# Four depthwise and pointwise layers on 8 cores: 32x64 tiles that feed two row blocks or two output groups

### What does this kernel compute?

```python
y = jax.nn.relu(x)
y = lax.conv_general_dilated(y, dw_kernel, window_strides=(1, 1), padding='SAME',
                             dimension_numbers=DN, feature_group_count=C)   # depthwise 3x3, C = 96
y = y + dw_bias
y = lax.conv_general_dilated(y, pw_kernel, window_strides=(1, 1), padding='SAME', dimension_numbers=DN)  # 1x1, 96 to 96
y = y + pw_bias
inv = gamma * lax.rsqrt(moving_var + 0.001)
y = y * inv + (beta - moving_mean * inv)
```

### Which lines change?

- A partition quadrant no longer holds one band for all groups: `HOME` gives each quarter of each of the three slots of `img` a (group, band) pair. Slots 0 and 1 hold groups 0 and 1, bands (0, 2) and (1, 3); slot 2 holds group 2, all four bands. The host packs inputs, weights and outputs so.
- Blocks of two rows are now rows q and q+4 of a strip (`row_pair`), and ScalarE writes them back so.
- In the dw phases a 32x64 tile (weights of two taps side by side) sends one pair of rows to two neighbouring blocks, beside two 32x32 tiles for the other two blocks. A phase has 72 matmuls (80 at the start of a layer) where it had 112, not counting split ones at the halo row.
- In the pw phases for output groups 0 and 1 a 32x64 tile gives both groups of one band (24 matmuls a phase); the third phase keeps 48 tiles of 32x32.
- VectorE adds three taps to the centre one (two at the start of a layer); where its rows meet the halo row, a further one-row instruction takes it. The depthwise bias moves from the copy to `z` into the centre tap.
- Copies between bands take three DMAs each where they took one, zeroing the halo takes two memsets for one, and `scale` is spread by two matmuls.

The diff without the packing on the host, the DMAs, the memsets and the spreading of `scale`:

```diff
@@ -24,10 +24,22 @@
 PARTITIONS = BANDS * GROUP
 
 
+QUADS = 4
+
+
+HOME = [[(q % 2, q // 2 * 2) for q in range(QUADS)],
+        [(q % 2, q // 2 * 2 + 1) for q in range(QUADS)],
+        [(2, q) for q in range(QUADS)]]
+
 HALO_ROW = [None, "below", "above", "below"]
-VECTOR_TAPS = [[4, 3, 5]] * LAYERS
-TENSOR_TAPS = [[t for t in range(TAPS) if t not in VECTOR_TAPS[l]] for l in range(LAYERS)]
-OWN = len(TENSOR_TAPS[0])
+
+
+CENTRE = (1, 1)
+SUMMED_FIRST = [(0, 1), (2, 1)]
+SUMMED = [(0, 1), (2, 1), (0, 2)]
+TENSOR_TAPS = [(2, 0), (1, 0), (0, 0), (2, 2), (1, 2), (0, 2)]
+OWN = len(TENSOR_TAPS)
+TAP_ORDER = [CENTRE, (0, 1), (2, 1)] + TENSOR_TAPS
 SCALAR_RELU = (2,)
 
 PAIRS = LAYERS * GROUPS
...
@@ -120,21 +132,24 @@
         def in_halo(l, row):
             return (row == BAND and HALO_ROW[l] == "below") or (row == -1 and HALO_ROW[l] == "above")
 
+        def image(part, g, dx):
+            if dx < 2:
+                return img[part, g, 0:SLOTS * PITCH].rearrange("p (r w) -> p r w", w=PITCH)[:, :, dx:dx + W]
+            return img[part, g, 1:SLOTS * PITCH + 1].rearrange("p (r w) -> p r w", w=PITCH)[:, :, 1:1 + W]
+
         def window(part, l, g, row, rows, dx):
-
             slot = slot_in(l, row)
-            whole = img[part, g, 0:SLOTS * PITCH].rearrange("p (r w) -> p r w", w=PITCH)
-            if dx < 2:
-                return whole[:, slot:slot + rows, dx:dx + W]
-            shifted = img[part, g, 1:SLOTS * PITCH + 1].rearrange("p (r w) -> p r w", w=PITCH)
-            return shifted[:, slot:slot + rows, 1:1 + W]
+            return image(part, g, dx)[:, slot:slot + rows, :]
+
+        def row_pair(part, l, g, row, dx):
+            slot = slot_in(l, row)
+            return image(part, g, dx)[:, slot:slot + SUBS + 1:SUBS, :]
 
         def flat_rows(g, slot, rows):
             return img[:, g, slot * PITCH + 1:(slot + rows) * PITCH + 1]
 
-        def tap_weight(l, g, k):
-
-            n = TAPS_AT + (l * GROUPS + g) * TAPS + k
+        def tap_weight(l, g, tap):
+            n = TAPS_AT + (l * GROUPS + g) * TAPS + TAP_ORDER.index(tap)
             return small[:, n:n + 1]
 
         def column(kind, l, g):
...
@@ -264,65 +291,95 @@
                 else:
                     pe.wait_ge(out_written, GROUPS * t + g + 1)
 
+            def tile(m, t, g, q, block, blocks, tap, start=False, stop=False):
+
+                l, n = layer(t), strip(t)
+                dy, dx = tap
+                at = TENSOR_TAPS.index(tap)
+                row = ROWS * n + block + dy - 1
+                part = slice(q * GROUP, (q + 1) * GROUP)
+                to = ps[m % 2][block * GROUP:(block + blocks) * GROUP, q, 0:BLK]
+                weights = diag[part, g, at:at + blocks, :].rearrange("p k o -> p (k o)")
+                if not any(in_halo(l, row + r * SUBS) for r in range(SUB_ROWS)):
+                    nc.tensor.matmul(to, weights, row_pair(part, l, g, row, dx), start=start, stop=stop)
+                    return
+                for r in range(SUB_ROWS):
+                    y = row + r * SUBS
+                    src = halo[part, g, dx:dx + W] if in_halo(l, y) else window(part, l, g, y, 1, dx)[:, 0, :]
+                    nc.tensor.matmul(to[:, r * W:(r + 1) * W], weights, src, start=(start and r == 0), stop=stop)
+
+            def merge(m, t, g, q, block, stop):
+                part = slice(q * GROUP, (q + 1) * GROUP)
+                return nc.tensor.matmul(ps[m % 2][block * GROUP:(block + 1) * GROUP, q, 0:BLK], ident[part, :],
+                                        zv[part, (GROUPS * t + g) % ZV_SLOTS, block:block + SUBS + 1:SUBS, :],
+                                        start=False, stop=stop)
+
             def depthwise(m, t, g):
-                l, n = layer(t), strip(t)
+                l = layer(t)
                 input_ready(pe, t, g)
                 if t == 0 and g == 0:
                     pe.wait_ge(borders_ready, 1)
                 if starts_layer(t):
                     pe.wait_ge(diag_ready, GROUPS * l + g + 1)
                     if l > 0:
-                        pe.wait_ge(near_copied, 16 * l)
+                        pe.wait_ge(near_copied, 16 * GROUPS * l)
                     if l > 1:
-                        pe.wait_ge(halo_zeroed, l - 1)
+                        pe.wait_ge(halo_zeroed, 2 * (l - 1))
                 if ends_layer(t) and l > 0:
-                    pe.wait_ge(far_copied, 16 * l)
+                    pe.wait_ge(far_copied, 16 * GROUPS * l)
                 bank_free(m)
-                for k, tap in enumerate(TENSOR_TAPS[l]):
-                    dy, dx = tap // K, tap % K
-                    for s in range(SUBS):
-                        row = ROWS * n + SUB_ROWS * s + dy - 1
-                        split = any(in_halo(l, row + r) for r in range(SUB_ROWS))
+                first = starts_layer(t)
+                for a in (0, 2):
+                    c = 2 - a
+                    for b in range(BANDS):
+                        tile(m, t, g, b, a, 2, (1, 0), start=(a == 0))
+                        tile(m, t, g, b, c, 1, (0, 0), start=(a == 0))
+                        tile(m, t, g, b, c + 1, 1, (2, 0), start=(a == 0))
+                for a in (0, 2):
+                    c = 2 - a
+                    for b in range(BANDS):
+                        tile(m, t, g, b, a, 2, (2, 0))
+                        tile(m, t, g, b, c, 1, (0, 2) if first else (1, 2))
+                        tile(m, t, g, b, c + 1, 1, (2, 2))
+                if first:
+                    for a in (0, 2):
                         for b in range(BANDS):
-                            part = slice(b * GROUP, (b + 1) * GROUP)
-                            to = ps[m % 2][s * GROUP:(s + 1) * GROUP, b, 0:BLK]
-                            if not split:
-                                nc.tensor.matmul(to, diag[part, g, k, :], window(part, l, g, row, SUB_ROWS, dx),
-                                                 start=(k == 0), stop=False)
-                                continue
-                            for r in range(SUB_ROWS):
-                                src = halo[part, g, dx:dx + W] if in_halo(l, row + r) else \
-                                    window(part, l, g, row + r, 1, dx)[:, 0, :]
-                                nc.tensor.matmul(to[:, r * W:(r + 1) * W], diag[part, g, k, :], src,
-                                                 start=(k == 0 and r == 0), stop=False)
-
-                q = GROUPS * t + g
-                pe.wait_ge(zv_ready, q + 1)
-                for s in range(SUBS):
+                            tile(m, t, g, b, a, 2, (1, 2))
+                pe.wait_ge(zv_ready, GROUPS * t + g + 1)
+                for a in (0, 2):
+                    c = 2 - a
                     for b in range(BANDS):
-                        part = slice(b * GROUP, (b + 1) * GROUP)
-                        last = nc.tensor.matmul(ps[m % 2][s * GROUP:(s + 1) * GROUP, b, 0:BLK], ident[part, :],
-                                                zv[part, q % ZV_SLOTS, SUB_ROWS * s:SUB_ROWS * (s + 1), :],
-                                                start=False, stop=True)
+                        tile(m, t, g, b, a, 2, (2, 2), stop=(a == 2))
+                        merge(m, t, g, b, c, stop=(a == 2))
+                        last = merge(m, t, g, b, c + 1, stop=(a == 2))
                 last.then_inc(dw_done, 1)
+
+            def z_of(t, k, part, b):
+
+                slot = 2 if k == 2 else b % 2
+                return z[part, (GROUPS * t + slot) % Z_SLOTS, HOME[slot].index((k, b)), :]
 
             def pointwise(m, t, o):
                 pe.wait_ge(z_ready, GROUPS * (t + 1))
                 bank_free(m)
-                for g in range(GROUPS):
-                    for b in range(BANDS):
+                for k in range(GROUPS):
+                    for b in range(BANDS) if o == 2 else range(o, BANDS, 2):
                         for s in range(SUBS):
                             part = slice(s * GROUP, (s + 1) * GROUP)
-                            last = nc.tensor.matmul(ps[m % 2][b * GROUP:(b + 1) * GROUP, s, 0:BLK],
-                                                    pw_bn[part, layer(t), g, o * GROUP:(o + 1) * GROUP],
-                                                    z[part, (GROUPS * t + g) % Z_SLOTS, b, :],
-                                                    start=(g == 0), stop=(g == GROUPS - 1))
+                            if o == 2:
+                                to, outs = slice(b * GROUP, (b + 1) * GROUP), slice(2 * GROUP, 3 * GROUP)
+                            else:
+                                to, outs = slice((b - o) * GROUP, (b - o + 2) * GROUP), slice(0, 2 * GROUP)
+                            last = nc.tensor.matmul(ps[m % 2][to, s, 0:BLK], pw_bn[part, layer(t), k, outs],
+                                                    z_of(t, k, part, b), start=(k == 0), stop=(k == GROUPS - 1))
                 last.then_inc(pw_done, 1)
 
```

(135 more changed lines are left out.)

### What does the profiler show before the change?

The page is one execution under the profiler, slowest core; times in us unless marked ns, Lnnn a source line. Parts: engine busy times, 40 slices in busy tenths (PEclk is TensorE's granted clock), DMA queues, the critical chain, the costliest instruction groups (busy, mean ns, idle before and its releaser), DMA issues.

```text
span 870.7 us, 55101 instructions; the slowest of 8 cores (865.3 to 870.7 us)
## 1 busy us (share of the span) xinstructions
PE 813.2 (93%) x27098; PEld 584.5 (67%) x27098; DVE 369.2 (42%) x197; ACT 447.4 (51%) x261; POOL 12.2 (1%) x21
## 2 busy tenths in 40 slices
PE   2778999999999999999999999999999999989986
PEld 0435778678787777667667877878966666556553
DVE  3842644443075434453066334533146344335310
ACT  2524665565365545564365455655464555446443
POOL 1000000000000000000000000000100000000000
PEclk9889999999999999999999999999999999999999
DMA  8992000000000000000000000000000330330233
GB/s 260 317 322 75 4 5 5 5 5 5 4 16 13 8 5 5 4 5 5 4 16 4 16 5 5 5 5 5 5 16 4 132 130 5 132 130 23 112 131 130
DMA packets 8186, 45.17 MB, mean 52 GB/s; under 512 B 608, under 2 KB 2464, under 8 KB 7584
## 3 DMA queue, kind: packets, MB, share of 16 engines
q1 hardware_dynamic: 7680, 40.95, 13.4%
q10 hardware_dynamic: 288, 0.70, 0.3%
HBM read 20.74 MB, written 19.35 MB: 46 GB/s over the span
## 4 chain that ended last, share of the span: by engine, by line
PE 92%; issue 3%; DMA 2%; ACT 2%; DVE 0%; SPq 0%; DVEq 0%; ACTq 0%
PE ps L290 54%; PE ps L316 27%; PE ps L304 9%; DMA img<-x_dram 2%; PE ps L296 1%; ACT z L370 1%; DVE zv L464 0%; ACT img L384 0%; ACT zv L361 0%; ACT img L352 0%; SPq L192 0%; DVEq L456 0%; ACTq L376 0%
## 5 line engine op out<-in xcount | busy, mean ns | idle before, releaser
L290 PE MATMUL ps<-img,diag 32*32 32x448 f32 x15912 | 553.3, 550 | 24.5 <-issue 21.2
L464 DVE SCALAR_TENSOR_TENSOR zv<-img,small,zv 128x1792 f32<-128x1792 f32 x168 | 349.5, 2084 | 447.0 <-ACT zv L361 444.0
L290 PEld LDWEIGHTS ps<-img,diag 32*32 32x32 f32 x15912 | 350.3, 103 | 154.9 <-issue 70.0
L370 ACT ACTIVATE z<-ps,small 128x1792 f32<-128x1792 f32 x84 | 147.5, 1755 | 329.9 <-PE ps L304 329.9
L316 PE MATMUL ps<-z,pw_bn 32*32 32x448 f32 x8064 | 262.8, 550 | 11.1 <-ACT z L370 7.4
L316 PEld LDWEIGHTS ps<-z,pw_bn 32*32 32x32 f32 x8064 | 171.6, 103 | 83.8 <-issue 32.9
L384 ACT ACTIVATE img<-ps,bias 128x1792 f32<-128x1792 f32 x84 | 147.3, 1754 | 68.3 <-PE ps L316 68.2
L304 PE MATMUL ps<-zv,small 32*32 32x448 f32 x2688 | 154.0, 545 | 1.8 <-DVE zv L464 1.2
L361 ACT ACTIVATE zv<-img,small 128x1792 f32<-128x1792 f32 x84 | 149.3, 1779 | 0.3
L304 PEld LDWEIGHTS ps<-zv,small 32*32 32x32 f32 x2688 | 64.8, 103 | 23.6 <-issue 9.3
L296 PE MATMUL ps<-img,diag 32*32 32x224 f32 x216 | 24.7, 354 | 0.0
(11 more groups left out here) (19 smaller groups left out, 8.1 us busy)
## 6 DMA issues: line engine op xcount, KB each, us to landing
out_dram<-img SPq DMA_DIRECT2D x21, 900.0 KB, 4.6
img<-x_dram SPq DMA_DIRECT2D x6, 2700.0 KB, 43.6
img<-x_dram SPq DMA_DIRECT2D x3, 1125.0 KB, 13.9
halo<-img SPq DMA_DIRECT2D x3, 252.0 KB, 2.9
img<-img SPq DMA_DIRECT2D x3, 252.0 KB, 3.6
pw_bn<-pw_dram ACTq DMA_DIRECT2D x1, 576.0 KB, 14.1
small<-small_dram ACTq DMA_DIRECT2D x1, 106.0 KB, 8.7
```

The source lines that it names most:

```text
L290: nc.tensor.matmul(to, diag[part, g, k, :], window(part, l, g, row, SUB_ROWS, dx), start=(k == 0), stop=False)
L370: nc.scalar.activation(z[:, q % Z_SLOTS, :, :], ps[m % 2][:, :, 0:BLK], ACT.Identity, bias=column(DW_BIAS, layer(t), g)).then_inc(z_ready, 1)
L464: nc.vector.scalar_tensor_tensor(out=zv[:, q % ZV_SLOTS, :, :], in0=window(slice(0, PARTITIONS), l, g, ROWS * n + dy - 1, ROWS, dx), scala ...
```

### How long did it take before?

| | |
|---|---|
| time, median of 2 runs | 882.88 us (874.94 and 890.82) |
| the profiled execution: its time | 872.53 us |
| its span, slowest core | 870.7 us (all cores 865.3 to 870.7 us, granted clock 0.987 to 0.994) |
| PE busy | 813.2 us (93%), 27,098 matmul records |
| PE weight loads busy | 584.5 us (67%), 27,098 records |
| ACT busy | 447.4 us (51%) |
| DVE busy | 369.2 us (42%) |
| POOL busy | 12.2 us (1%) |
| the chain that ended last | PE 92%, issue 3%, DMA 2%, ACT 2% |

### What happened to the run time?

Run time went up by 688.7%.

The changed kernel takes 6,896.05 us (median of 11 runs, 6,895.14 to 6,908.81), the kernel before 890.04 us beside it (10 runs, 873.58 to 918.41). The ratio is 7.887, 95% interval 7.877 to 7.897; it goes by the undisturbed runs, which for the kernel before are those near 874 us. The changed kernel is slower.

What follows compares the result with a forecast made beforehand. The prediction took TensorE's number of passes to bound the kernel. Passes of 603 us, 113 us of loading, layer starts and tail, and 28 us of waits summed to 744 us; it forecast 740 us, range 670 to 850 us.

Steps and rivals of the forecast that it cites:

- The rounds of twelve matmuls fall to the columns' 392 ns: Rounds with 12 or 8 instructions, 24 of 27 a strip: each pass takes 392 ns for its columns instead of 451 ns.
- The sum: Whole kernel: 603 us of TensorE passes, 113 us of loading, layer starts and tail, 28 us of waits; 744 us.
- The rival: Mixed tile widths: the array empties at each change, eight steps of about 550 ns a round pass; above 4,000 us; slower 0.13.
- 113 us of loading, layer starts and tail: Time outside the matmul passes: what 758 us of passes left in the kernel before, kept unchanged for the new one.
- The number of passes bounds TensorE: Matmuls on TensorE: passes at 28.2 ns each, not columns, set the time; 26,880 passes make 758 us before the change.
- the sum's 451 ns: The three narrow pointwise rounds of a strip: each round pass keeps 451 ns, sixteen tiles at 28.2 ns.
- 28 us for waits of the pointwise phases on ScalarE: Shortened pointwise phases: 1 us added a strip because ScalarE must finish before the third phase's bank is free.
- VectorE's third sum stays off the path: Third sum on VectorE: adds 150 us to 369 us busy, yet stays beneath TensorE with little slack.

### Why was the prediction wrong?

It forecast 740 us and a faster kernel; the kernel takes 6,896 us. The main cause: in the dw phases a 32x64 tile stands between pairs of 32x32 tiles, and at every change of width the whole array finishes before the next tile, or even its weights, may start. With the very same instructions in another order, all wide tiles of a phase ahead of all narrow ones, the kernel took 842.69 us.

- **The rounds of twelve matmuls fall to the columns' 392 ns: the step that failed.** The sum gave a mixed round the overlap that the trace shows for rounds of one width. It had no row of a mixed round. Such a round took eight steps for its two passes, 8 x 1.655 = 13.2 us, where the sum had 2 x 0.392 = 0.78 us. Splitting each wide tile into two narrow ones in the same order brought 855.13 us, so four neighbours on one quadrant, the pairs of rows and VectorE's third sum were not the reason. Giving each wide tile the narrow ones of another quadrant as neighbours left 6,938.36 us, so it is not only the quadrant that empties. With the wide tiles first, the two changes of width in a phase cost no more than about 0.2 us each (an estimate: 5.46 us for the phase at a clock of 1.00 against 5.06 us for its passes), so the loss is that of the overlap, not the emptying itself.
- **The rival, an array that empties at each change, over 4,000 us: the right mechanism, given too small a chance (0.13 for slower in all).** Eight steps a round is what the timeline shows; the rival had 550 ns for a step of one pass, and a step of both passes is 0.89 us at a clock of 1.00, 0.445 us a pass. The Trainium skill's page "TensorEngine Tiling (Array Packing)", section "Key Properties", says that a change of tiling mode drains TensorE; the trace agrees, with 1.40 to 1.45 us without any weight load ahead of each change. With nothing in the traces against that rule, a change that makes 4,032 such steps should have had the rival as its likeliest case.
- **The clock: missing from the prediction.** The rival was priced at the clock of the kernel before (mean 0.99). With one or two tiles at a time the granted clock fell to 0.50, the lower level of 1.2 GHz, 0.544 in the mean. Around the pointwise phases from 585.19 to 594.41 us of the changed kernel it read 0.50 at 586 to 588 us, 1.00 at 592 to 594 us, with 84 passes in 2 us, and again 0.50 at 600 to 602 us, with 4 passes. In the kernel with half the changes a step takes 0.89 us at 1.00 (1.665 us at 0.50); 4,032 of those, 218 us of pointwise phases (28 x 7.79) and 113 us of loading, layer starts and tail (what the prediction took from the kernel before) would be an estimated 3,920 us. The other 3,000 us or so come with the clock, by this estimate. One run of the kernel with half the changes gave 3,260.0 us on a core at 0.635 and 2,617.1 us on one at 0.813. The Trainium skill's page "TensorE: Matmul & The Clock Gate", section "What's actually happening", says that a clock gate is set by how busy TensorE has lately been; the three windows agree in direction, while no run here sets the activity apart from the order of the tiles.
- **The number of passes bounds TensorE, and fewer and wider tiles relieve it: borne out for rounds of one width.** With the wide tiles first, three pointwise phases took 7.79 us at a clock of 1.00; the sum's terms give 7.4 us (12 round passes of 392 ns, 6 of 451 ns), and the kernel before took 8.8 us for its 288 passes. In another such stretch the two wide phases took 4.76 us, 397 ns for each of 12 round passes, and the narrow one 3.08 us, 513 ns for each of six, more than the sum's 451 ns. No kernel that ran had a mixed round at 392 ns.
- **744 us for the sum: about 30 to 100 us below the kernel with the wide tiles first.** There a core at a clock of 0.958 took 773.3 us, one at 0.854 took 838.4 us. The sum took its durations at 1.00. Three phases of that kernel's pointwise work went from 7.79 us to 9.31 us at 0.81. The sum's 28 us for waits of the pointwise phases on ScalarE were too much: the core at 0.958 waited 9.2 us there.
- **VectorE's third sum stays off the path: held.** 521.7 us busy against a forecast 519, and in the 842.69 us kernel TensorE is busy 96% of the span and VectorE 62%.

### What carries over to other kernels?

Order matmuls by the shape of their tile first: with 2, 12, 24 and 48 changes of width in a phase the same work took 843, 1,376, 3,305 and 6,896 us, in part because the granted clock fell as well. What stands between two changes costs a step of 0.89 us or more (448 columns, two passes, a clock of 1.00), so it should hold at least a full round of tiles, better several. Before a packed layout gets a second tile shape, look for a row of the trace in which both shapes meet; without one, the overlap of the pure rounds is no price for the mixed ones.

### What did the runs show that was not expected?

- A step costs the same whatever part of a round it holds: 0.89 us at a clock of 1.00 for 4 or 8 passes, 1.09 us at 0.81 for 8 or 16, 1.63 to 1.69 us at 0.50 for 2, 4 or 8.
- The clock fell also in dense kernels: the core means are 0.854 to 0.958 with the wide tiles first and 0.914 to 0.993 with narrow ones alone in the dw phases, in the profiled runs, where the kernel before has 0.987 to 0.994. Over all six runs of each they reach from 0.849 to 0.960 and from 0.844 to 0.993, so it is not shown that the wide tiles lower it. Where it fell it stood at a steady 0.81 (495 to 523 us on core 6 with the wide tiles first, 300 to 380 us on core 1 with narrow ones alone), and a dw phase with the wide tiles first took 6.49 us there against 5.46 us at 1.00. With the wide tiles first the kernel is only 3.5% faster than before, while its fastest core, at 0.958, spans 773.3 us. Why these kernels are granted less stays open.
- Much of the gain needs no wide tile in the dw phases: with narrow ones alone there (22,036 passes for 27,098) a core at a clock of 0.993 took 785.3 us, where the cores of the kernel before take 865.3 to 870.7 us at 0.987 to 0.994.
- The clock row and the durations disagree at the start of the changed kernel. In the windows from 100 to 340 us the granted clock reads 1.00, yet wide passes take 975 ns, and in 3100 to 3200 us they take 976 ns at 0.50. By the durations the array ran at the lower level from the first mixed round on; why the row says otherwise no run here tells.
